# A graph attention layer in split float32: the second group's v by seven products, and a reordered front

**Profile.** One profiled execution on the slowest core, in us unless ns is written; L12 is line 12 of the kernel. 1 busy time (PEld: TensorE's weight loads), 2 busy tenths in 40 slices (PEclk: granted clock), 3 DMA queues, 4 the chain that ended last, 5 costly groups with the idle time before them and its releaser, 6 DMA issues.

```text
span 460.2 us, 9293 instructions
## 1 busy us (share of the span) xinstructions
PE 449.6 (98%) x3343; PEld 429.3 (93%) x3343; DVE 336.9 (73%) x618; ACT 263.1 (57%) x443; POOL 327.2 (71%) x292
## 2 busy tenths in 40 slices
PE   7999999999999999999999999999999999999994
PEld 5788998999999999999999999999999999999983
DVE  4889798767768677676877677677667767765676
ACT  4645444766573746657374756648375664837352
POOL 1203979788879697787959778796977878797213
PEclk9999999999999999999999999999999999999998
DMA  8943341586270736427082633608173450502204
GB/s 203 249 119 78 107 90 27 144 220 209 49 230 10 189 100 147 139 61 218 6 213 72 177 108 76 205 5 240 44 182 103 89 195 1 180 4 93 91 1 183
DMA packets 72806, 55.88 MB, mean 121 GB/s; under 512 B 20560, under 2 KB 55376, under 8 KB 72784
## 3 DMA queue, kind: packets, MB, share of 16 engines
q1 hardware_dynamic: 72336, 55.20, 43.6%
q10 hardware_dynamic: 448, 0.39, 0.3%
HBM read 38.80 MB, written 16.78 MB: 121 GB/s over the span
## 4 chain that ended last, share of the span: by engine, by line
PE 92%; POOL 3%; SPq 2%; DMA 1%; DVE 0%; ACT 0%; issue 0%; POOLq 0%; DVEq 0%
PE product L366 60%; PE attended L366 9%; PE attended L456 9%; PE raw_logits L419 9%; PE raw_logits L421 3%; DMA x_sb<-in_L_gnn_wq 1%; PE raw_logits L366 1%; POOL xT L1259 1%; SPq L249 1%; POOL t_raw L1306 1%; SPq L253 1%; SPq L286 0%; PE attended L439 0%; POOL t_split L1310 0%; PE attended L464 0%
## 5 line engine op out<-in xcount | busy, mean ns | idle before, releaser
L1259 POOL TENSOR_TENSOR xT<-halfT,xT 128x1024 fp32r<-128x1024 f32 x30 | 72.1, 2430 | 62.1 <-ACT xT L602 62.1
L366 PE MATMUL product<-w_split,xT 128*128 128x256 f32 (+1 forms) x624 | 98.1, 307 | 1.2 <-DVE xT L865 1.2
L1310 POOL TENSOR_TENSOR t_split<-t_raw,t_split 128x512 fp32r<-128x512 f32 x60 | 77.2, 1299 | 29.1 <-ACT t_split L660 29.1
L366 PEld LDWEIGHTS product<-w_split,xT 128*128 128x128 f32 x624 | 86.1, 190 | 6.9 <-DVE xT L865 1.6
L366 PE MATMUL product<-t_split,m_split 128*128 128x256 f32 x720 | 91.2, 283 | 0.5 <-POOL t_split L1310 0.5
L366 PEld LDWEIGHTS product<-t_split,m_split 128*128 128x128 f32 x720 | 89.4, 192 | 1.9 <-issue 0.6
L366 PE MATMUL product<-xT,m_split 128*128 128x256 f32 (+1 forms) x588 | 80.7, 292 | 0.0
L366 PEld LDWEIGHTS product<-xT,m_split 128*128 128x128 f32 x588 | 76.9, 191 | 3.2
L981 DVE TENSOR_TENSOR x_sb<-attended,x_sb 128x512 f32<-128x512 f32 x60 | 39.7, 683 | 34.2 <-PE attended L456 34.0
L419 PE MATMUL raw_logits<-xT,zT 128*128 128x256 f32 x256 | 61.0, 329 | 0.0
L421 PE MATMUL raw_logits<-xT,zT 128*128 128x128 f32 x256 | 57.0, 223 | 0.0
(11 more groups left out here) (106 smaller groups left out, 722.7 us busy)
## 6 DMA issues: line engine op xcount, KB each, us to landing
x_sb<-in_x SPq DMA_DIRECT2D x16, 1024.0 KB, 5.0
x_quads<-in_x SPq DMA_DIRECT2D x60, 256.0 KB, 4.5
out<-x_sb SPq DMA_DIRECT2D x15, 1024.0 KB, 4.5
adj_sb<-in_adj SPq DMA_DIRECT2D x128, 16.0 KB, 1.8
t_raw<-in_L_gnn_wk SPq DMA_DIRECT2D x16, 64.0 KB, 3.7
x_sb<-in_L_gnn_wq SPq DMA_DIRECT2D x2, 512.0 KB, 5.7
out<-x_sb SPq DMA_DIRECT2D x4, 256.0 KB, 2.0
x_sb<-in_L_gnn_weight SPq DMA_DIRECT2D x6, 128.0 KB, 4.0
```

What stands on the lines that cost most here:

```text
L366: mm = nc.tensor.matmul(bank, stationary(c, s), moving(c, t), start=(starts and c == 0 and s == t), stop=(c == last and s == LOW), skip_gr ...
L1259: nc.gpsimd.tensor_tensor(xT[:, slot, h * H:(h + 1) * H, LOW, :], halfT[:, h], xT[:, slot, h * H:(h + 1) * H, HIGH, :].bitcast(F32), ALU.s ...
L1310: nc.gpsimd.tensor_tensor(t_split[:, i, :, LOW, :], t_raw[:, i], t_split[:, i, :, HIGH, :].bitcast(F32), ALU.subtract).then_inc(t_low, 1)
```

**Old kernel.**

| what | value |
| --- | --- |
| time, median of 3 | 462.14 us (462.05 to 462.64) |
| the profiled execution | 462.2 us, span 460.2 us, granted clock 0.996 |
| PE busy | 449.6 us (98%) |
| DVE, ACT, POOL busy | 336.9 us (73%), 263.1 us (57%), 327.2 us (71%) |
| chain that ended last | PE 92%, POOL 3% |
| ACT, high part of one t_split (L660) | mean 622 ns |
| POOL, low part of one t_split (L1310) | mean 1299 ns |

**Task.**

```python
def _L0_gnn_ref(feature, graph, weight, wq, wk):
    output = jnp.einsum('bni,io->bno', feature, weight)
    q = jnp.einsum('bni,io->bno', feature, wq)
    k = jnp.einsum('bni,io->bno', feature, wk)
    alpha = jnp.einsum('bno,bmo->bnm', q, k)
    alpha = jnp.maximum(alpha, 0.0) * (graph != 0).astype(alpha.dtype)
    alpha = jax.nn.softmax(alpha, axis=1)
    return jnp.einsum('bnm,bmo->bno', alpha, output)
x = _layernorm(x + _L0_gnn_ref(x, adj, L0_gnn_weight, L0_gnn_wq, L0_gnn_wk), axis=-1)
```

**Patch.** Group 1 enters the general step, so its v is seven products, and the special orders of its step go (`third` vanishes, `second` keeps a few differences). In the front, tile 2 is loaded by both queues right behind the first half of w, v of tile 0 is made ahead of M, and two idle products go. The logits of group 0 run chunk by chunk, each waiting for its block of z. In the first step GpSimd takes all of its work for group 1 in one run after the sums of M, and ScalarE takes the high parts of the sums for group 1 between those of z. VectorE turns x of group 1 ahead of the split of M.

```diff
-        FANCY = 2
+        FANCY = 1
@@ front, PE
+        FIRST_UNITS = ((1, 0), (1, 1), (2, 0), (2, 1), (3, 0), (3, 1), (1, 2), (2, 2), (3, 2), (0, 0), (0, 1),
+                       (0, 2), (1, 3), (2, 3), (3, 3), (0, 3))
+        TURN_WQ_AFTER = {(0, 0): (0, 1), (0, 1): (2, 3)}
...
-            idle_products(16)
+            idle_products(14)
@@ first step, PE
+            def first_logits():
+                pe.wait_ge(m_kept, H)
+                for c in range(C):
+                    pe.wait_ge(first_z_low, c + 1)
+                    for r in range(R):
...
-                pe.wait_ge(first_z_low, 1)
-                v_tile(0, 0, FIRST_V_BANK)
-                logits_of(0, 0, first=True)
+                first_logits()
@@ second step, PE
-                pe.wait_ge(z_added, 3 * (g - 1) + 1)
-                v_tile(slot, 0)
-                logits_of(g, slot)
-                v_tile(slot, 1)
-                v_tile(slot, 2)
-                v_tile(slot, 3)
+                v_product(g, slot, 1)
+                pe.wait_ge(residual_added, R * g)
+                v_product(g, slot, 5)
...
@@ first step, ScalarE
-                    m_sums_part(0)
-                    first_z_part(0)
-                    m_sums_part(1)
-                    first_z_part(1)
-                    first_z_part(2)
                     turn_part(0)
                     turn_part(1)
+                    first_z_part(0)
+                    t_parts(T_ORDER[0:1])
+                    m_sums_part(0)
+                    t_parts(T_ORDER[1:2])
+                    first_z_part(1)
+                    t_parts(T_ORDER[2:4])
+                    m_sums_part(1)
+                    first_z_part(2)
                     first_z_part(3)
-                    v_part(g, FIRST_TILES[3], 3)
-                    t_parts(T_ORDER[0:2])
                     keep(g + 1, 0, 1)
-                    t_parts(T_ORDER[2:3])
@@ first step, VectorE
                 for k in range(H):
                     add_m(k)
-                for k in range(H):
-                    m_sums_part(k)
-                turn_half(0, 0, True)
                 first_z_part(0)
-                turn_half(0, 1, True)
+                m_sums_part(0)
                 for i in range(1, C - 1):
                     first_z_part(i)
                 w_sum_part(2)
                 first_z_part(C - 1)
                 turn_links(0, 0, 0)
-                w_sum_part(3)
-                v_part(0, FIRST_TILES[3], 3)
+                m_sums_part(1)
                 fold_and_mask(0)
@@ first step, GpSimd
                 if first:
-                    for i in (0, 1, 2):
-                        add_t(g + 1, i, first)
-                    for i in T_ORDER[0:3]:
-                        t_part(g + 1, i)
-                    add_t(g + 1, 3, first)
-                    t_part(g + 1, 3)
+                    pool.wait_ge(m_added, 4 * H)
+                    turn_lows()
+                    for i in range(R):
+                        add_t(g + 1, i, first)
+                    for i in T_ORDER:
+                        t_part(g + 1, i)
                     return
```

More of the change, by code:

```diff
@@ L108, in gnn_layer @@
         adj_loaded = [sem("adj_loaded0"), sem("adj_loaded1")]
-        x_tile1_loaded, x_tiles23_loaded, x_tile0_loaded = sem("x_tile1_loaded"), sem("x_tiles23_loaded"), sem("x_tile0_loaded")
+        x_tile_loaded = [sem(f"x_tile_loaded{r}") for r in range(R)]
         w_loaded = [sem(f"w_loaded{h}") for h in range(2)]
@@ L211, in plain_v_before @@
         def plain_v_before(g):
-            return 2 * R if g == G - 1 else R * g
+            return FANCY * R if g == G - 1 else R * g
         def w_rows_of(c, s):
@@ L231, in two_rows @@
             return flat.rearrange("p (j n) -> p j n", n=W)
-        FIRST_UNITS = ((1, 0), (1, 1), (2, 0), (2, 1), (3, 0), (3, 1), (1, 2), (2, 2), (3, 2), (1, 3), (2, 3), (3, 3))
-        TURN_WQ_AFTER = (3, 2)
+        FIRST_UNITS = ((1, 0), (1, 1), (2, 0), (2, 1), (3, 0), (3, 1), (1, 2), (2, 2), (3, 2), (0, 0), (0, 1),
+                       (0, 2), (1, 3), (2, 3), (3, 3), (0, 3))
+        TURN_WQ_AFTER = {(0, 0): (0, 1), (0, 1): (2, 3)}
         END_BANKS = (attended[0], attended[1], product[0], product[1], attended[0])
@@ L244, in gnn_layer, with load_tile @@
                    raw_logits[:, 2:4].rearrange("p r s n -> p (r s n)"), attended[0][:], attended[1][:]]
-        def load_tiles(queue, quadrants, first, last, loaded):
-            blocks_of = slice(first * C, (last + 1) * C)
+        def load_tile(queue, quadrants, r):
+            blocks_of = slice(r * C, (r + 1) * C)
             for q in quadrants:
-                queue.dma_start(x_quads[q * Q:(q + 1) * Q, blocks_of], x_cols[0, q, :, blocks_of]).then_inc(loaded, 16)
+                queue.dma_start(x_quads[q * Q:(q + 1) * Q, blocks_of], x_cols[0, q, :, blocks_of]).then_inc(x_tile_loaded[r], 16)
         def load_w(queue, quadrants, h):
@@ L256, in load_front @@
         def load_front(queue, quadrants):
-            load_tiles(queue, quadrants, 1, 1, x_tile1_loaded)
+            load_tile(queue, quadrants, 1)
             load_w(queue, quadrants, 0)
+            load_tile(queue, quadrants, 2)
         def turned_wq(j):
@@ L271, in steps @@
             step(1, 0, 1, second=True)
-            step(2, 1, 0, third=True)
+            step(2, 1, 0)
             step(3, 1, 1)
@@ L320, in _ @@
             load_front(sp, (0, 1))
-            load_tiles(sp, range(C), 2, 3, x_tiles23_loaded)
+            load_tile(sp, range(C), 3)
             load_w(sp, range(C), 1)
             load_quads(wk_quads[:, 0:C], wk_cols[0], wk_loaded[0])
-            load_tiles(sp, range(C), 0, 0, x_tile0_loaded)
+            load_tile(sp, range(C), 0)
             for h in range(2):
@@ L388, in z_product, with v_tile @@
                 mm.then_inc(z_done, 1)
-            def v_tile(slot, r, banks=V_BANK):
-                split_product(two_rows(product[banks[r]][:]), lambda c, s: xT[:, slot, c, s, r * P:(r + 1) * P],
+            def v_tile(slot, r):
+                split_product(two_rows(product[V_BANK[r]][:]), lambda c, s: xT[:, slot, c, s, r * P:(r + 1) * P],
                               w_rows_of).then_inc(v_ready, 1)
@@ L405, in v_product, with logits_of @@
                 mm.then_inc(v_done, 1)
-            def logits_of(g, slot, first=False, tiles=range(R)):
+            def first_logits():
[3 more added lines that the diff above has]
+                    for r in range(R):
+                        rows = slice(r * P, (r + 1) * P)
+                        nc.tensor.matmul(raw_logits[:, r], zT[:, c, HIGH, rows], xT[:, 0, c, :, rows],
+                                         start=(c == 0 and r % H == 0), stop=False, skip_group_check=True)
+                        mm = nc.tensor.matmul(raw_logits[:, r, HIGH], zT[:, c, LOW, rows], xT[:, 0, c, HIGH, rows],
+                                              start=False, stop=(c == C - 1), skip_group_check=True)
+                mm.then_inc(logits_ready, 1)
+            def logits_of(g, slot, tiles=range(R)):
                 for r in tiles:
[L409 to L413, removed]
+                    if r % H == 0:
                         pe.wait_ge(z_low, 2 * (g - 1) + r // H + 1)
@@ L474, in _ @@
             pe.wait_ge(blocks_cleared, 1)
-            idle_products(16)
+            idle_products(14)
             for r, c in FIRST_UNITS:
                 if c == 0:
-                    pe.wait_ge(tile_low, r)
+                    pe.wait_ge(tile_low, FIRST_TILES.index(r) + 1)
                 if c < H:
@@ L486, in _ @@
                     mm.then_inc(v_ready, 1)
-                if (r, c) == TURN_WQ_AFTER:
+                if (r, c) in TURN_WQ_AFTER:
                     pe.wait_ge(identity_ready, 2)
-                    for j in range(C):
+                    for j in TURN_WQ_AFTER[r, c]:
                         turn_wq(j)
@@ L495, in _ @@
                               lambda c, s: wqT[:, c, s, :]).then_inc(m_ready, 1)
-            pe.wait_ge(tile_low, R)
             def first_left(c, i, s):
@@ L503, in first_step @@
             def first_step():
+                pe.wait_ge(v_low, R)
                 for i in range(C):
-                    if i > 0:
-                        pe.wait_ge(v_low, i)
                     for c in range(C):
@@ L512, in first_step, with step @@
                     mm.then_inc(first_z_ready, 1)
-                pe.wait_ge(first_z_low, 1)
-                v_tile(0, 0, FIRST_V_BANK)
-                logits_of(0, 0, first=True)
-            def step(g, half, slot, first=False, second=False, third=False, last=False):
+                first_logits()
+            def step(g, half, slot, first=False, second=False, last=False):
                 if first:
@@ L521, in step @@
                 pe.wait_ge(turned_low, halves_before(g) + 2)
-                plain = second or third
-                if plain:
-                    pe.wait_ge(v_low, R if second else R * g - R + 2)
```

(158 more changed lines are left out.)

**Forecast.** PE, busy for 98% of the span, was taken to bound the kernel. 462.1 - 2.2 saved + 7 lost (6 waiting for z in the logits, 1 for softmax and residuals) = about 467 us, range 463.5 to 470.5.

**Outcome.** Run time went up by 3.5%.

The changed kernel took 478.41 us (median of 5, 477.36 to 479.85) against 462.09 us before: ratio 1.035, 95% interval 1.0337 to 1.0363. It is 16.3 us slower; 467.0 us was forecast, with a range of 463.5 to 470.5. The profiled execution of the changed kernel is one of its two shortest, 477.38 us.

A forecast was written before the change was run, and what follows sets the result against it.

The forecast's parts named there:

- The savings: First two steps: seven-product v saves 1.1 us, GpSimd wait 0.47, front wait for wq perhaps 0.6; together about 2.2 us.
- The first wait: Logits of group 0 wait for z blocks that ScalarE rounds behind GpSimd-made t sums; ending near 21, not 14.8: 6 us lost.
- The second step: Softmax of group 0 behind M's second sums, and residuals ahead of v's second product, may cost 1 us more.
- The other side: GpSimd's differences come early enough to leave z's rounding undisturbed; only savings remain, about 460 us; chance of faster 0.14.

**Why the prediction had the direction and missed the size.**

The main cause: the change reorders ScalarE and VectorE in the first two steps so that work TensorE (PE) needs stands behind work that is not due yet, or behind work that waits for another engine. PE waits 4.1 us for z in the first logits and 8.1 us for a sum of v in the second step, and runs at a lower clock after each. Undoing the two moves behind these waits brought the kernel from 478.4 to 467.75 us; putting ScalarE's copy of product 7 of v ahead of the normalisation, and VectorE's sum of it ahead of turning x, on top of both brought it to 465.1 us. The kernel before took 462.5 us beside these runs.

- **The savings (forecast 2.2 us): about as said.** From the timelines, tile 0's v went ahead of M for 2.04 us where it had cost 2.72, so 0.7 us were won there; the 0.47 us wait for the t sum vanished; v of group 1 takes 10.1 us of matmuls at the full clock in place of 11.0. Together 2.1 us.
- **The first wait (forecast 6 us, the logits to end 21 us after M): right in cause; that the size fits so closely is partly luck.** ScalarE's rounding of z's block 1 stands behind t sums that GpSimd makes (two of them and M's first sums, not one as the prediction had it), and the logits ended 20.94 us after M. With z and the sums of M put ahead of the t sums again on ScalarE, and nothing else changed, the kernel took 473.3 us, 1.0226 of before in place of 1.035, and the wait was gone. The composition differs: only 4.13 us of it is a wait. The other 2.1 us are the last three chunks of the logits, 4.89 us in place of 2.76, at a granted clock of 0.50 (1.2 GHz). The prediction had no term for the clock, and it had z's last block ready near 20 us after M, where it was ready at 18.9. Our estimate: with that block and the last chunk at the full clock (a quarter of 3.68 us) the logits would have ended 19.8 us after M, so the low clock made up for about 1.1 us. The Trainium skill, "TensorE: Matmul & The Clock Gate", section "Architectural detail: the array is 16× 32×32, not 1× 128×128", says that ScalarE and VectorE take their queues strictly in order; the trace agrees, with ScalarE idle for 8.39 us in front of the t sum while PE went on to finish blocks 1 to 3 of z.
- **The second step (forecast 1 us): this term failed.** It measured 11 us (the stretch grew by 9.6 us although 1.4 us of the savings lie in it): 0.83 us for the residuals, which the term had named, 8.09 us ahead of product 3 of v, and 1.8 us of low clock behind it (the two products after the wait took 4.64 us in place of 2.88). The prediction named the softmax and the residuals, and no load. It passed over the move of the last w sum's subtraction from the first step to the end of the second on VectorE. That subtraction reads the buffer into which group 1's rows of x are loaded; SyncE's queue stood 40.8 us for it, and the load of x for group 3, which VectorE has to turn ahead of the sum that PE wants, stood behind in that queue. With that subtraction moved to the first step alone, the kernel took 474.9 us, x for group 3 left 7.3 us sooner, and the wait fell to 3.50 us. The Trainium skill, "DMA: Bandwidth & Descriptors", section "Anatomy of one DMA — SWDGE (gpsimd) path", says that a wait on a semaphore is done by the sequencer that issues, before dispatch, and not by the DMA engine. The trace agrees for this queue: nothing left it between 33.0 and 73.94 us.
- **Under the late load lay another chain.** This too the term had left out. The remaining 3.5 us came from ScalarE's copy of product 7 of v, behind a normalisation that waited 3.68 us for GpSimd's shift in the run just told. With that copy and its sum put first, on top of both moves, the wait was gone and the kernel took 465.1 us.
- **The other side (the savings alone, 460 us, if GpSimd's differences came early enough to leave the rounding of z undisturbed)** did not happen in any run. Even with all three orders changed the kernel is 0.6% slower than before (1.0043 to 1.0077): waits of 1.00, 1.32 and 1.72 us for a t sum, the residuals and a copy of z stand against the 2.1 us won, which leaves about 0.7 us of the 2.6 not accounted for. Whether an order exists that keeps the gain was not tried.

**What to carry to other kernels.**

When a change moves an instruction on an in-order engine, ask not only who waits for its result but also which buffer it frees, which load waits for that buffer, and what stands behind that load in the queue. A step that saves 1 us of matmuls by needing sums from three other engines has to have them in time for each product: walk every engine's program against PE's due times. A wait of 4 us costs more than 4 us if the clock falls with it. And two waits need not add: here two moves won 10.7 us together and 5.1 and 3.5 us alone.

**What the runs showed of the hardware.**

Granted clock of the stretches around PE's waits in the changed kernel (columns: stretch, us; busy of PE, PEld, DVE, ACT, POOL; clock, DMA share, GB/s):

```profile
33.50:44.40 10.90, 10.90 (x50) 9.03 (x49) 4.45 (x11) 3.08 (x4) 6.31 (x4) 1.00 0.57 111
44.40:49.50 5.10, 1.01 (x9) 0.86 (x7) 2.50 (x2) 4.10 (x7) 5.10 (x4) 0.78 0.00 0
49.50:53.80 4.30, 4.25 (x20) 4.25 (x21) 3.34 (x5) 1.42 (x3) 4.30 (x4) 0.50 0.02 4
53.80:60.00 6.20, 6.20 (x52) 6.20 (x52) 4.12 (x11) 1.92 (x5) 1.38 (x1) 0.98 0.00 0
```

And with both moves, around the wait of 3.49 us that ends at 78.48:

```profile
75.00:78.50 3.50, 0.02 (x1) 0.02 (x1) 2.00 (x4) 2.89 (x5) 1.95 (x5) 1.00 0.34 96
78.50:83.00 4.50, 4.50 (x25) 4.50 (x26) 4.37 (x8) 3.22 (x6) 4.50 (x4) 0.62 1.15 252
```

After a wait of 4.13 us PE was busy for 4.25 of the next 4.30 us at a granted clock of 0.50, 1.2 GHz. After the wait of 3.49 us the clock was still full through the wait and fell once PE was working again: two products took 4.46 us (78.48 to 82.94) in place of 2.88. With the subtraction of the w sum alone moved, a wait of 3.50 us was followed by 5.28 us for the same two (84.63 to 89.91). So waits of one length cost 1.6 and 2.4 us more.

The subtraction of the w sum took longer beside GpSimd's work: 2.51 us on VectorE, in the run with that subtraction alone moved, where it started 0.43 us after GpSimd's split of the turned x:

```profile
38.46 2.51 DVE L942 TENSOR_TENSOR w_split<-x_sb,w_split 128x512 fp32r<-128x512 f32 x1
```

With ScalarE's z put ahead of the t sums as well it took 2.52 us at the same place. In the changed kernel the four subtractions of this shape took 0.67 to 0.90 us, the first two while GpSimd stood idle. GpSimd's two splits took 5.19 us beside the long subtraction against 4.74 in the changed kernel, where VectorE was idle beside most of them, and the wait in the first logits grew from 4.13 to 4.58 us. No run varies this alone, so that the two engines hold each other up is likely from these rows, but not shown.
